# One change to a four-loop kernel: backward split moved to ScalarE and GpSimd, earlier logarithm, fewer spare matmuls, later waits in the experts

## The chip, the cores and the metric

The kernel runs on one core of a Trainium2 chip. The metric is the time of one execution in device microseconds; lower is better. A program's time is the median of several runs, and one more execution is profiled.

## What is computed

A first stage of shifted taps and eight residual stages after it, over 4 batches x 750 tokens x 64 features. 743 positions of each batch are left after the taps, and are held as 6 tiles of 124, or 744 columns. The stages are worked off in four loops over the batches. The change touches two of the loops: the third (attention with rotary embedding, a mixture of experts, attention, a tree of 255 nodes) and the fourth (a two-way selective scan, a mixture of experts). Of the reference, cut:

```python
# third loop's experts: top 2 of 8, gated
hh = silu(flat @ w1[e].T) * (flat @ w3[e].T)
out = out + weights[:, e:e + 1] * (hh @ w2[e].T)

# fourth loop: scan, forward and over the flipped sequence
dlt, Bp, Cp = split(x @ xW, [DTR, DTR + DS])
delta = softplus(dlt @ dtW + dtB)
dA = exp(delta[..., None] * A)
dBx = (delta * x)[..., None] * Bp[:, :, None, :]
h = a * h + bb                          # over t, for 128 channels x 16 states
y = einsum('bdn,bn->bd', h, c)          # then + Dp * x, gated, projected

# fourth loop's experts: top 2 of 8
h = gelu(einsum('bsd,dh->bsh', xn, W1[e]) + b1[e])
y = y + (einsum('bsh,hd->bsd', h, W2[e]) + b2[e]) * w_full[..., e, None]
```

## The kernel before

Every engine has a program of its own, written by hand in the order in which it runs; semaphores join them, and at the end of each part all engines meet. The program's `batches()` runs the whole stage for one batch after the other, so within the fourth loop nothing of one batch overlaps with the next.

**The scan** (`scan3_pe`, `scan3_act`, `scan3_dve`, `scan3_pool`) has two ways, forward ("f") and backward ("b"), each with buffers of its own (`WAYS[0]` in FB, `WAYS[1]` in tree_w; in the code `ahead` and `behind`). Ahead of the scans TensorE (PE) projects, ScalarE (ACT) empties PSUM. `low_rank(di)` empties the 4 rows `dl` and the 96 rows `bc` of a way; from `dl` PE projects the step size, `step(di)` empties that, and softplus makes `delta` of it: ScalarE takes Abs and Exp (L488, L490) and the logarithm (L495, for which it loads another table), VectorE (DVE) the small-value form (L500 to L505) and the choice between them (L511, L513). Meanwhile the 96 rows `bc` (B and C, three copies) are split into three bf16 parts by `split_rows_dve` on VectorE: L1651, L1653, L1655, L1657, L1659 in turn, each after the one before. PE multiplies the last buffer of parts with 0/1 selectors and so spreads one row of B or C over 128 partitions.

A step k of the 16 of one way is: PE spreads B (the drive, two matmuls of L2293, into one of two PSUM pairs, the third only once scan 0 is done); VectorE multiplies it by `dx` (L2450) and scans (L2455) with the decay that ScalarE made (L2365, Exp); PE spreads C (the reads, also L2293), ScalarE copies that to SBUF (L2373), GpSimd (POOL) multiplies it with the scanned states (L2395), and PE adds the product up in PSUM (L2302). Buffers of decay, scan and product come in twos: decay k and product k-2 must be over before their buffers are taken again. After the 16 steps of the forward way VectorE splits the backward `bc`, makes the backward `delta` and `dx`, closes the forward sum (L2406, L2409) and starts the backward steps.

`pe_fill(pe, us)` issues `int(us * 17)` spare bf16 matmuls of 128x128 (L416), which compute nothing that is used. In the scan they stand before the drives of step 0 (2.6 ahead of both ways, 5.5 more ahead of the backward way) and before the drives of step 2 (9.4 forward, 2.0 backward):

```python
if C is RD and i == 2:
    if di == 1:
        pe.wait_ge(S("a3_y"), past("a3_y") + 1)
    pe_fill(pe, (9.4, 2.0)[di])
```

**The experts** (`experts_pe`, `experts_act`, `experts_dve`) run in steps k = 0 to 2n-1: two halves of 372 columns, n tiles of hidden units (n = 11 in the third loop, "f1e", with a gate; n = 8 in the fourth, "f3e"). At step k PE does the up projection (L1678, L1679, L1680; twice with a gate), then spreads the routing weights (L1703), then, two steps late, the down projection of step k-2 (L1716, with L1719 for a bias). ScalarE takes the activation (L1731), VectorE multiplies (L1743 with a gate, L1749). When k is the last of a half, VectorE waits until PE has drained the half's sum and adds it to the result (L1757). Before the first step PE waits for both splits: `xsplit` (the tokens) and `wsplit` (the routing weights, again `split_rows_dve`). Ahead of these waits stand spare matmuls, or in the third loop's batches after the first the last units of the tree of the batch before (`side_pe`, `side_act`).

## Time and profile before

| | us |
|---|---|
| median of 3 runs | 3108.51 (3108.21 to 3110.03) |
| profiled execution, its own time | 3095.91 |
| its span, first to last instruction | 3094.1 |
| third loop's experts, first batch | about 1398.8 to 1437.9 of the span |
| fourth loop, four batches | from about 2335 to the end |
| busy share of the span, from the page | TensorE 87%, VectorE 60%, ScalarE 43%, GpSimd 20% |
| mean granted TensorE clock | 0.910 |

The profile is of one execution. Its page gives each engine's busy time, the chain that ended last and groups of instructions; the trace behind it gives single instructions with start, duration and what ended the idle time before them. Durations here come from that execution, and times are from the span's start. `DVEq`, `ACTq`, `PEq` are the sequencers' own steps, such as a drain that signals. The scan instruction is TENSOR_TENSOR_SCAN in the trace; in the order of a built program it is printed as SCALAR_TENSOR_TENSOR.

### The profile page before, as it was taken

The page shows a single profiled execution, that of the slowest core. Times are in us where ns is not written, and L with a number is a line of the kernel's source. Part 1 is how long each engine was busy: PE and PEld are TensorE (multiplying, and loading weights), DVE is VectorE, ACT ScalarE, POOL GpSimd, SP SyncE. Part 2 cuts the span into 40 slices and gives each one's busy share as a digit, 9 for nine tenths or more (in the row PEclk, how much of TensorE's full clock was granted, in tenths as well). Part 3 has the DMA queues.
Part 4 walks back from the last instruction along what each step waited for, and adds up shares of the span by engine and source line. Part 5 has one row for each costly group of instructions (what it writes and reads, how often), then busy time and mean ns, then how long its engine had stood idle before and what let it go on. Part 6 is the DMA issues. An engine that isn't in the chain of part 4 may idle for free.

```text
span 3094.1 us, 49508 instructions
## 1 busy us (share of the span) xinstructions
PE 2693.5 (87%) x19389; PEld 1696.3 (55%) x19389; DVE 1859.3 (60%) x3260; ACT 1317.3 (43%) x2545; POOL 608.0 (20%) x463
## 2 busy tenths in 40 slices
PE   7998888889888889889989889889898797887978
PEld 5554354565565566667545445445445475654746
DVE  6676781862763753355455456356336859678595
ACT  4444316325325334232364355355305545464453
POOL 2334400000000000000031222222263505234051
PEclk9899859699699799789999999999899999999999
DMA  4000000000000000010000000000000000000000
GB/s 151 6 1 1 1 1 2 1 2 1 1 2 1 1 2 1 1 40 17 1 1 1 0 1 1 1 1 1 1 0 1 1 4 1 1 4 1 4 1 4
DMA packets 11074, 20.45 MB, mean 7 GB/s; under 512 B 9449, under 2 KB 9689, under 8 KB 9945
## 3 DMA queue, kind: packets, MB, share of 16 engines
q1 hardware_dynamic: 10840, 17.29, 1.6%
q8 instruction: 152, 2.49, 0.3%
q14 instruction: 82, 0.67, 0.1%
HBM read 16.17 MB, written 0.76 MB: 5 GB/s over the span
## 4 chain that ended last, share of the span: by engine, by line
PE 47%; DVE 22%; DVEq 9%; issue 6%; ACT 5%; ACTq 2%; POOLq 2%; PEldq 2%; POOL 1%; PEld 1%; DMA 1%; SPq 1%
PE psum L416 7%; DVEq L2454 5%; DVE SCB L2455 4%; PE psum L1782 4%; PE psum L436 4%; DVE mx L1046 4%; PE psum L1783 3%; PE psum L999 3%; PE psum L982 3%; PE psum L455 3%; PE psum L934 2%; PE psum L1716 2%; PE psum L427 1%; PE psum L843 1%; ACT SCB L1033 1%
## 5 line engine op out<-in xcount | busy, mean ns | idle before, releaser
L416 PE MATMUL psum<-identb 128*128 128x128 bf16 x6497 | 429.8, 233 | 24.7 <-DVEq L2410 14.4
L416 PEld LDWEIGHTS psum<-identb 128*128 128x128 bf16 x6497 | 413.2, 106 | 52.8 <-issue 27.8
L2395 POOL TENSOR_TENSOR SCB<-SCB,FB 128x744 f32<-128x744 f32 x128 | 226.4, 1769 | 472.6 <-DVE SCB L2455 448.6
L1046 DVE TENSOR_REDUCE mx<-psum 124x2 f32<-124x248 f32 (+2 forms) x360 | 253.6, 754 | 51.2 <-PE psum L941 23.7
L1848 POOL TENSOR_TENSOR weights<-sx_all 124x512 f32<-124x512 f32 x24 | 31.6, 1315 | 1262.7 <-DVE sx_all L1804 1224.9
L1033 ACT ACTIVATE SCB<-psum 124x744 f32<-124x744 f32 x360 | 215.7, 650 | 98.7 <-PE psum L985 71.0
L1851 POOL TENSOR_TENSOR weights<-weights,sx_all 124x512 f32<-124x512 f32 x144 | 162.6, 1129 | 469.5 <-DVE sx_all L1804 281.2
L934 PE MATMUL psum<-FB 96*124 96x124 bf16 (+2 forms) x720 | 190.4, 343 | 51.2 <-DVE mx L1046 40.6
L2455 DVE TENSOR_TENSOR_SCAN SCB<-SCB,psum 128x743 f32<-128x743 f32 x128 | 217.8, 1701 | 10.4 <-issue 1.3
L1783 PE MATMUL psum<-tree_w,weights 127*124 127x512 f32 x384 | 207.1, 621 | 0.0
L2302 PE MATMUL psum<-SCB,weights 128*128 128x372 f32 x512 | 182.6, 478 | 16.3 <-POOL SCB L2395 16.3
L1796 ACT ACTIVATE sx_all<-psum,weights 124x64 f32<-124x64 f32 x744 | 162.6, 328 | 52.8 <-PE psum L1783 48.8
L982 PE MATMUL psum<-FB 99*124 99x372 bf16 x720 | 158.0, 303 | 19.5 <-ACT SCB L1033 11.0
L1804 DVE TENSOR_TENSOR sx_all<-psum,weights 124x512 f32<-124x512 f32 x99 | 67.9, 690 | 172.8 <-PE psum L1783 172.2
L402 ACT ACT_TABLE_LOAD x85 | 109.1, 1283 | 137.2 <-SPq L2704 102.3
L436 PE MATMUL psum<-FB,weights 64*128 64x372 f32 (+4 forms) x368 | 151.5, 550 | 16.9 <-ACTq L445 11.2
L1071 DVE COPY tree_w<-psum 128x372 f32<-128x372 f32 x32 | 17.5, 546 | 238.8 <-PEq L1004 238.8
L934 PEld LDWEIGHTS psum<-FB 96*124 96x124 bf16 x720 | 102.1, 157 | 104.3 <-DVE mx L1046 74.8
L982 PEld LDWEIGHTS psum<-FB 99*124 99x124 bf16 x720 | 88.0, 134 | 123.1 <-ACT SCB L1033 107.0
L2293 PE MATMUL psum<-Hb,selbn 96*128 96x372 bf16 (+2 forms) x512 | 104.8, 328 | 58.1 <-DVE SCB L2455 55.8
L770 POOL TENSOR_TENSOR SCB<-SCB,FB 128x744 f32<-128x744 f32 x64 | 112.8, 1763 | 175.2 <-DVE SCB L701 159.5
L443 ACT ACTIVATE FB<-psum 128x372 f32<-128x372 f32 (+4 forms) x164 | 74.0, 474 | 164.2 <-PE psum L427 73.8
(446 smaller groups left out, 5294.0 us busy)
## 6 DMA issues: line engine op xcount, KB each, us to landing
weights<-pack_dram SPq DMA_DIRECT2D x3, 1497.0 KB, 10.6
tree_w<-selectors_dram SPq DMA_DIRECT2D x1, 2048.0 KB, 9.1
tree_w<-w2s_dram SPq DMA_DIRECT2D x1, 2048.0 KB
tree_w<-w2s_dram SPq DMA_DIRECT2D x1, 2032.0 KB
tree_w<-ups_dram SPq DMA_DIRECT2D x1, 1920.0 KB, 7.9
vtok<-x_dram SPq DMA_DIRECT2D x8, 186.0 KB
tree_w<-selectors_dram SPq DMA_DIRECT2D x1, 960.0 KB, 4.6
weights<-pack_dram SPq DMA_DIRECT2D x1, 790.0 KB, 4.3
```

Of the source, the lines that this page charges most:

```text
L416: pe.matmul(PS[:, bank, 384:512], identb[:, :], identb[:, :], start=True, stop=True)
L436: pe.matmul(ps[0:rows, 0:CH], weights, src[:, cols(c)], start=True, stop=True).then_inc(A.full, 1)
L934: ins = pe.matmul(ps[0:P0, m, 0:wd], Q6[0:96, e * NH + n, tcols(i)], K6[0:96, n, kc * CH:kc * CH + wd], start=True, stop=True)
L982: ins = pe.matmul(ps[0:P0, m, 0:wd], K6[0:99, n, tcols(j)], Q6[0:99, e * NH + n, c * CH + off:(c + 1) * CH], start=True, stop=True)
L1033: act.activation(PT[ku % 4][:, :, 0:wd], ps[0:P0, :, 0:wd], ACT.Exp).then_inc(SB.free, 1)
L1046: dve.tensor_reduce(mx[:, e, 2 * p:2 * p + 2, kc, i], ps[0:P0, :, 0:wd], AX.X, ALU.max).then_inc(SA.free, 1)
L1783: pe.matmul(ps[0:P0, :], lower[0:127, tcols(t)], W2N[0:127, 1, 512 * m:512 * m + 512], start=False, stop=True).then_inc(S("f2_full"), 1)
L1796: ins = act.activation(RING[g % 3][:, d, :], TREE_BANKS[g % 2][0:P0, d * D:(d + 1) * D], ACT.Identity, scale=TREE_X[b % 2][:, t, 8 * m + d ...
L1851: pool.tensor_tensor(part_sum, part_sum, flat, ALU.add).then_inc(S("f2_added"), 1)
L2302: ins = pe.matmul(y[:, c, 0:CH], P("ident"), RC[i % 2][:, cols(c)], start=(i == 0), stop=(i == n - 1))
L2395: pool.tensor_tensor(RC[k % 2], RS[k % 2], CS[k % 2], ALU.mult).then_inc(S(f"a3{dn}_read"), 1)
L2455: dve.tensor_tensor_scan(fl(RS[k % 2]), fl(RA[k % 2]), fl(ps), 0.0, ALU.mult, ALU.add).then_inc(S(f"a3{dn}_scanned"), 1)
```

## The change

1. In the forward scan ScalarE and GpSimd split the backward `bc`; VectorE no longer does so between the scans. ScalarE has five new activations (k = 1, 2, 6, 7, 11 of the forward way), GpSimd two additions (before its products 3 and 8). ScalarE makes each part and its negative, masked copy (in `behind["dx"]`), GpSimd adds the copy to what is left. Two semaphores are new: `a3b_minus`, `a3b_rest`.
2. ScalarE takes the forward logarithm before it empties `low_rank(1)`, not after.
3. The spare matmuls before the forward step 2 are 6.6 in place of 9.4: 112 in place of 159.
4. In both experts PE waits for the split routing weights only before their first use, behind the first up projection, and in their place for ScalarE to have emptied the turned weights. VectorE takes the first half's sum at step n+2 and not at step n-1.

```diff
--- before.py
+++ after.py
@@ -88,7 +88,7 @@
 
 PER_BATCH = dict(
     a0_decay=16, a0_read=16, a0_scanned=16, a0_summed=16, a2_probs=6, a2_probs_used=6, a3_bc=2, a3_conv=2,
-    a3_delta=2, a3_dl=2, a3_split=2, a3_u=2, a3_xs=2, a3_y=2, a3b_decay=16, a3b_read=16, a3b_reads_free=16,
+    a3_delta=2, a3_dl=2, a3_split=2, a3_u=2, a3_xs=2, a3_y=2, a3b_minus=2, a3b_rest=2, a3b_decay=16, a3b_read=16, a3b_reads_free=16,
     a3b_scanned=16, a3b_summed=16, a3f_decay=16, a3f_read=16, a3f_reads_free=16, a3f_scanned=16, a3f_summed=16,
     f0_high=5, f0_mplaced=48, f0_parts=5, f0_probs_used=36, f0_stacked=2, f1_high=2, f1_mplaced=48,
     f1_parts=2, f1_probs_used=9, f1_rotated=2, f1_stacked=2, f1e_act=22, f1e_act_used=22, f1e_hidden=22,
@@ -1679,7 +1679,7 @@
             pe.matmul(out, EW[:, 1, o:o + 128], Xa[:, cols(c)], start=False, stop=False)
             return pe.matmul(out, EW[:, 2, o:o + 128], Xb[:, cols(c)], start=False, stop=True)
 
-        def experts_pe(pe, tag, n, w1, w3, sel, w2, b2, bank_empty=None):
+        def experts_pe(pe, tag, n, w1, w3, sel, w2, b2, weights_split, bank_empty=None):
 
 
             CA = chan(f"{tag}_up", singles(0, 2))
@@ -1700,6 +1700,8 @@
                     ps, w = CB.put()
                     if w > 0:
                         pe.wait_ge(CB.free, w)
+                    if k == 0:
+                        pe.wait_ge(S(weights_split), past(weights_split) + 1)
                     pe.matmul(ps[:, 0:CH], sel[:, t * 128:(t + 1) * 128], Hb[2][0:96, cols(c)], start=True, stop=True).then_inc(CB.full, 1)
                 if k >= 2:
                     i = k - 2
@@ -1734,6 +1736,14 @@
         def experts_dve(dve, tag, n, gated):
             CB = chan(f"{tag}_side", None)
             CY = chan(f"{tag}_y", None)
+
+            def take(c):
+                ps, w = CY.get()
+                dve.wait_ge(CY.full, w)
+                ts = slice(c * CT, (c + 1) * CT)
+                dve.tensor_tensor(of_batch(h_all)[:, ts, :], of_batch(h_all)[:, ts, :], ps[0:P0, 0:CT * D].rearrange("p (t n) -> p t n", n=D),
+                                  ALU.add).then_inc(CY.free, 1)
+
             for k in range(n * NC):
                 dve.wait_ge(S(f"{tag}_act"), past(f"{tag}_act") + k + 1)
                 src = SAr[k % 3]
@@ -1749,13 +1759,9 @@
                 dve.tensor_tensor(HH[k % 3], SAr[k % 3], ps[:, 0:CH], ALU.mult).then_inc(CB.free, 1)
                 dve.drain().then_inc(S(f"{tag}_hidden"), 1)
                 dve.sem_inc(S(f"{tag}_act_used"), 1)
-                if k % n == n - 1:
-                    c = k // n
-                    ps, w = CY.get()
-                    dve.wait_ge(CY.full, w)
-                    ts = slice(c * CT, (c + 1) * CT)
-                    dve.tensor_tensor(of_batch(h_all)[:, ts, :], of_batch(h_all)[:, ts, :], ps[0:P0, 0:CT * D].rearrange("p (t n) -> p t n", n=D),
-                                      ALU.add).then_inc(CY.free, 1)
+                if k >= n and k % n == 2:
+                    take(k // n - 1)
+            take(NC - 1)
             dve.drain()
 
         UNITS2 = 8 * T
@@ -1912,9 +1918,9 @@
             pe_turn(pe, H, W96, 96, "f1_w96")
             side_pe(pe, "f1_w96", 7.0)
             pe.wait_ge(S("f1_xsplit"), past("f1_xsplit") + 1)
-            pe.wait_ge(S("f1_wsplit"), past("f1_wsplit") + 1)
             pe.wait_ge(ups_split, 1)
-            experts_pe(pe, "f1e", KT1, UP1, UP3, selmoe, "f1_w2", None, tree_banks_empty)
+            pe.wait_ge(S("f1_w96T"), past("f1_w96T") + 1)
+            experts_pe(pe, "f1e", KT1, UP1, UP3, selmoe, "f1_w2", None, "f1_wsplit", tree_banks_empty)
 
         def ffn1_act(act):
             act_norm(act, 2 * T, "f1_n")
@@ -2285,7 +2291,7 @@
                             if C is RD and i == 2:
                                 if di == 1:
                                     pe.wait_ge(S("a3_y"), past("a3_y") + 1)
-                                pe_fill(pe, (9.4, 2.0)[di])
+                                pe_fill(pe, (6.6, 2.0)[di])
                             if w > 0:
                                 pe.wait_ge(S(f"a3{dn}_scanned") if C is RD else C.free, w)
                             for c in range(2):
@@ -2344,14 +2350,35 @@
                 act.drain()
 
             ahead, behind = WAYS
+
+            def split_behind(k):
+                r, tmp, of, parts = slice(0, 96), behind["tmp"], behind["dx"], behind["parts"]
+                if k == 1:
+                    act.activation(parts[0][r, :], behind["bc"][r, :], ACT.Identity)
+                    act.drain()
+                if k == 2:
+                    act.activation(of[r, :], parts[0][r, :], ACT.Identity,
+                                   scale=P("split1")[r, :]).then_inc(S("a3b_minus"), 1)
+                if k == 6:
+                    act.wait_ge(S("a3b_rest"), past("a3b_rest") + 1)
+                    act.activation(parts[1][r, :], tmp[r, :], ACT.Identity)
+                    act.drain()
+                if k == 7:
+                    act.activation(of[r, :], parts[1][r, :], ACT.Identity,
+                                   scale=P("split2")[r, :]).then_inc(S("a3b_minus"), 1)
+                if k == 11:
+                    act.wait_ge(S("a3b_rest"), past("a3b_rest") + 2)
+                    act.activation(parts[2][r, :], tmp[r, :], ACT.Identity)
+                    act.drain().then_inc(S("a3_split"), 1)
+
             gated(0, "f")
             low_rank(0)
             gated(1, "b")
             act_table(act, ACT.Exp)
             step(0, "f")
             softplus_act(act, ahead["t"], ahead["a"], "a3f_sp")
+            softplus_ln_act(act, ahead["a"], ahead["delta"], "a3f_sp")
             low_rank(1)
-            softplus_ln_act(act, ahead["a"], ahead["delta"], "a3f_sp")
             step(1, "b")
             act_table(act, ACT.Exp)
             for di, dn in enumerate("fb"):
@@ -2372,6 +2399,8 @@
                             act.wait_ge(S(f"a3{dn}_read"), past(f"a3{dn}_read") + i - 1)
                         act.activation(CS[i % 2].rearrange("p (c n) -> p c n", c=2), ps[:, :, 0:CH],
                                        ACT.Identity).then_inc(RR.free, 1)
+                    if di == 0:
+                        split_behind(k)
                     if di == 0 and k == 5:
                         act.activation(behind["a"], behind["t"], ACT.Abs)
                         act.drain()
@@ -2386,8 +2415,15 @@
 
         def scan3_pool(pool):
 
+            r, behind = slice(0, 96), WAYS[1]
             for dn in "fb":
                 for k in range(DS):
+                    if dn == "f" and k in (3, 8):
+                        n = 1 if k == 3 else 2
+                        src = behind["bc"] if k == 3 else behind["tmp"]
+                        pool.wait_ge(S("a3b_minus"), past("a3b_minus") + n)
+                        pool.tensor_tensor(behind["tmp"][r, :], src[r, :], behind["dx"][r, :],
+                                           ALU.add).then_inc(S("a3b_rest"), 1)
                     pool.wait_ge(S(f"a3{dn}_scanned"), past(f"a3{dn}_scanned") + k + 1)
                     pool.wait_ge(chan(f"a3{dn}_reads", None).free, past(f"a3{dn}_reads_free") + k + 1)
                     if k >= 2:
@@ -2432,7 +2468,10 @@
                 dve.sem_inc(S("a3_conv"), 1)
             for di, dn in enumerate("fb"):
                 w3, Z = f"a3{dn}_", WAYS[di]
-                split_rows_dve(dve, Z["bc"], Z["tmp"], "a3_bc", "a3_split", di + 1, Z["parts"])
+                if di == 0:
+                    split_rows_dve(dve, Z["bc"], Z["tmp"], "a3_bc", "a3_split", 1, Z["parts"])
+                else:
+                    dve.wait_ge(S("a3_split"), past("a3_split") + 2)
                 softplus_small_dve(dve, Z["a"][:, :], Z["dx"][:, :], mask8[:, :], f"a3{dn}_sp")
                 softplus_end_dve(dve, Z["t"][:, :], Z["delta"][:, :], Z["dx"][:, :], mask8[:, :],
                                  f"a3{dn}_sp").then_inc(S("a3_delta"), 1)
@@ -2473,8 +2512,8 @@
             pe_turn(pe, A, W96, 96, "f3_w96")
             pe_fill(pe, 4.0)
             pe.wait_ge(S("f3_xsplit"), past("f3_xsplit") + 1)
-            pe.wait_ge(S("f3_wsplit"), past("f3_wsplit") + 1)
-            experts_pe(pe, "f3e", NE, UPX, None, selbn, "f3_w2", "f3_b2")
+            pe.wait_ge(S("f3_w96T"), past("f3_w96T") + 1)
+            experts_pe(pe, "f3e", NE, UPX, None, selbn, "f3_w2", "f3_b2", "f3_wsplit")
 
         def ffn3_act(act):
             act_norm(act, 2 * T, "f3_n", ACT.Exp)
```

How the change moves instructions, at three places. The first is ScalarE in the fourth loop, first batch, from the forward step size on: the x2 rows of 4x372 and 96x372 are the backward `dl` and `bc`, L495 is the logarithm with its table. Before:

```order
L443 ACTIVATE FB<-psum,weights 128x372 x2
L488 ACTIVATE FB<-FB 128x744
L490 ACTIVATE FB<-FB 128x744
L443 ACTIVATE tree_w<-psum 4x372 x2
L443 ACTIVATE tree_w<-psum 96x372 x2
L495 ACT_TABLE_LOAD
L495 ACTIVATE FB<-FB 128x744
L443 ACTIVATE tree_w<-psum,weights 128x372 x2
L402 ACT_TABLE_LOAD
```

and now:

```order
L443 ACTIVATE FB<-psum,weights 128x372 x2
L488 ACTIVATE FB<-FB 128x744
L490 ACTIVATE FB<-FB 128x744
L495 ACT_TABLE_LOAD
L495 ACTIVATE FB<-FB 128x744
L443 ACTIVATE tree_w<-psum 4x372 x2
L443 ACTIVATE tree_w<-psum 96x372 x2
L443 ACTIVATE tree_w<-psum,weights 128x372 x2
L402 ACT_TABLE_LOAD
```

The load and the logarithm stand ahead of the emptying of `dl` and `bc`, for whose first half PE waits.

The second is VectorE between the last forward scan and the first backward step. Before:

```order
L2455 SCALAR_TENSOR_TENSOR SCB<-SCB,psum 128x743
L1651 CAST tree_w<-tree_w 96x744
L1653 SCALAR_TENSOR_TENSOR tree_w<-tree_w,weights 96x744
L1655 CAST tree_w<-tree_w 96x744
L1657 SCALAR_TENSOR_TENSOR tree_w<-tree_w,weights 96x744
L1659 CAST Hb<-tree_w 96x744
L500 TENSOR_SCALAR tree_w<-tree_w 128x744
L501 TENSOR_SCALAR mask<-tree_w 128x744
L503 TENSOR_TENSOR tree_w<-tree_w 128x744
...
L2409 TENSOR_TENSOR FB<-FB 128x744
L2450 TENSOR_TENSOR psum<-psum,tree_w 128x744
```

and now:

```order
L2494 SCALAR_TENSOR_TENSOR SCB<-SCB,psum 128x743
L500 TENSOR_SCALAR tree_w<-tree_w 128x744
L501 TENSOR_SCALAR mask<-tree_w 128x744
L503 TENSOR_TENSOR tree_w<-tree_w 128x744
...
L2445 TENSOR_TENSOR FB<-FB 128x744
L2489 TENSOR_TENSOR psum<-psum,tree_w 128x744
```

The five instructions of the split are gone; the softplus stands right behind the last scan.

The third is ScalarE in forward steps 1 and 2, and 5 and 6, of the change (L2392 the decay, L2400 the copy of the reads, L2405 the Abs that stood there before, the 96x744 rows are new):

```order
L2400 ACTIVATE FB<-psum 128x744
L2357 ACTIVATE tree_w<-tree_w 96x744
L2392 ACTIVATE SCB<-FB,nA 128x743
L2400 ACTIVATE FB<-psum 128x744
L2360 ACTIVATE tree_w<-tree_w,weights 96x744
L2392 ACTIVATE SCB<-FB,nA 128x743
...
L2400 ACTIVATE FB<-psum 128x744
L2405 ACTIVATE tree_w<-tree_w 128x744
L2392 ACTIVATE SCB<-FB,nA 128x743
L2400 ACTIVATE FB<-psum 128x744
L2364 ACTIVATE tree_w<-tree_w 96x744
L2392 ACTIVATE SCB<-FB,nA 128x743
```

Each new activation stands behind the copy of its step and ahead of the next decay; before, only the Abs and the Exp of the backward softplus (steps 5 and 8) stood in such places.

## Rows read from the trace of the kernel before

**Rows 1.** Timeline, ScalarE: start us, us, engine line op out<-in [idle before <-releaser]

```profile
2359.84 1.28 ACT L495 ACT_TABLE_LOAD   x1
2361.13 0.82 ACT L495 ACTIVATE FB<-FB 128x744 f32<-128x744 f32 x1
```

**Rows 2.** Timeline, TensorE, same stretch

```profile
2358.87 1.51 PE L436 MATMUL psum<-tree_w,weights 4*128 4x372 f32 x4 [0.77 <-ACTq L445]
2360.31 4.24 PE L416 MATMUL psum<-identb 128*128 128x128 bf16 x44
2364.34 1.17 PE L2293 MATMUL psum<-Hb,selbn 96*128 96x512 bf16 x6
2365.36 9.04 PE L416 MATMUL psum<-identb 128*128 128x128 bf16 x159
```

**Rows 3.** Timeline, VectorE, forward step 2

```profile
2374.75 0.94 DVE L2450 TENSOR_TENSOR psum<-psum,FB 128x744 f32<-128x744 f32 x1 [4.29 <-PE psum L2293]
```

**Rows 4.** Timeline, TensorE, the fill ahead of step 0 in the second batch

```profile
2549.00 2.63 PE L416 MATMUL psum<-identb 128*128 128x128 bf16 x44
```

**Rows 5.** Windows: stretch, its us, busy us of five engines, granted clock, DMA

```profile
2361.00:2362.00 1.00, 1.00 (x14) 1.00 (x12) 0.02 (x1) 0.99 (x3) 0.00 (x0) 0.53 0.00 0
```

**Rows 6.** Timeline, TensorE, a step of the forward scan

```profile
2385.35 0.81 PE L2293 MATMUL psum<-Hb,selbn 96*128 96x512 bf16 x4 [0.55 <-DVE SCB L2455]
```

**Rows 7.** Timeline, ScalarE, the same step

```profile
2385.33 0.92 ACT L2365 ACTIVATE SCB<-FB,nA 128x743 f32<-128x743 f32 x1 [0.95 <-DVE SCB L2455]
```

**Rows 8.** Timeline, GpSimd, the same step

```profile
2385.38 1.76 POOL L2395 TENSOR_TENSOR SCB<-SCB,FB 128x744 f32<-128x744 f32 x1 [0.84 <-DVE SCB L2455]
```

**Rows 9.** Timeline, VectorE, between the scans

```profile
2411.27 0.52 DVE L1651 CAST tree_w<-tree_w 96x744 bf16<-96x744 f32 x1
2411.87 2.31 DVE L1653 SCALAR_TENSOR_TENSOR tree_w<-tree_w,weights 96x744 f32<-96x744 bf16 x1
...
2414.89 0.99 DVE L1657 SCALAR_TENSOR_TENSOR tree_w<-tree_w,weights 96x744 f32<-96x744 bf16 x1
...
2416.61 0.55 DVE L500 TENSOR_SCALAR tree_w<-tree_w 128x744 f32<-128x744 f32 x1
...
2425.01 0.94 DVE L2450 TENSOR_TENSOR psum<-psum,tree_w 128x744 f32<-128x744 f32 x1
```

**Rows 10.** Timeline, GpSimd, the last forward product

```profile
2411.43 1.96 POOL L2395 TENSOR_TENSOR SCB<-SCB,FB 128x744 f32<-128x744 f32 x1 [0.85 <-DVE SCB L2455]
```

**Rows 11.** Timeline, TensorE, ahead of the backward step 0

```profile
2415.07 5.36 PE L416 MATMUL psum<-identb 128*128 128x128 bf16 x93
2420.28 1.11 PE L2293 MATMUL psum<-Hb,selbn 96*128 96x512 bf16 x6
```

**Rows 12.** Source view of L1678: idle before it, us and times, by releaser

```profile
  DVEq L1660: 3.6, 4
```

**Rows 13.** Timeline, TensorE, fourth loop's experts around the half

```profile
2512.58 0.33 PE L1678 MATMUL psum<-FB,expert_w 128*128 128x372 bf16 x1
...
2513.46 0.86 PE L1716 MATMUL psum<-weights,SCB 128*124 128x64 f32 x6
```

**Rows 14.** Timeline, TensorE, third loop's experts, first batch and start of the second

```profile
1398.75 0.32 PE L1678 MATMUL psum<-FB,expert_w 128*128 128x372 bf16 x1 [0.92 <-issue]
...
1399.69 0.32 PE L1703 MATMUL psum<-Hb,selmoe 96*128 96x372 bf16 x1
...
1417.41 0.76 PE L1716 MATMUL psum<-weights,SCB 128*124 128x64 f32 x6
...
1419.11 0.76 PE L1716 MATMUL psum<-weights,SCB 128*124 128x64 f32 x6
...
1421.69 0.76 PE L1716 MATMUL psum<-weights,SCB 128*124 128x64 f32 x6
...
1437.00 0.86 PE L1716 MATMUL psum<-weights,SCB 128*124 128x64 f32 x6 [0.26 <-DVEq L1750]
...
1627.42 0.32 PE L1678 MATMUL psum<-FB,expert_w 128*128 128x372 bf16 x1 [1.65 <-issue]
```

## The prediction

> **What bounds the kernel now.** I read the page first, for the engines' shares: no engine is full, TensorE's 87% is the most, so the question is which one is waited for in each stretch that the change touches. The fourth loop has four batches that run one after the other and look alike, so I then read the timeline of its first batch engine by engine, from the step size to the experts, and compared the other three with it at the places that matter. All sums are per batch first.
>
> In the steps of a scan VectorE is the bound: it multiplies and scans without a gap, 14 steps from 2374.75 to 2411.27 or 2.61 us a step [rows 3, 9], and the others wait for its scan: TensorE 0.55 us [rows 6], ScalarE 0.95 us [rows 7], GpSimd 0.84 us [rows 8]. At two places VectorE isn't the bound. Before the forward step 2 it stands idle for 4.29 us, until TensorE has run 159 spare matmuls and the drives behind them [rows 2, 3]. And between the scans it works alone, on the split and the softplus, while TensorE finished its drives for the backward way long before they are used [rows 9, 11]. In both experts TensorE is the bound, but for a gap at the start and one at the half [rows 12 to 14].
>
> **1. Fewer spare matmuls.** 47 of 159 go, at 9.04 / 159 = 0.057 us each [rows 2]: 2.67 us less. VectorE waited 4.29 us for them, so all of it would be gained: 2.67 us a batch, if TensorE started where it starts now.
>
> **2. Logarithm first.** It doesn't start there. TensorE waited 0.77 us for ScalarE to empty the backward `dl`, and only then projected the step size, ran 44 spare matmuls and the drives of steps 0 and 1, and began the 159 [rows 2]. In front of that `dl` ScalarE now has a table load of 1.28 us and a logarithm of 0.82 us [rows 1]. So TensorE's whole row moves 2.10 us later. VectorE gets its logarithm earlier, but that buys nothing. A drive can be used about 0.35 us after the modelled end of the spare matmuls ahead of it (2374.75 against 2365.36 + 9.04) [rows 2, 3], so that of step 0 comes at 2360.31 + 4.24 + 0.35 + 2.10 = 2367.0, where VectorE now begins step 0 at about 2365.2 (2374.75 less 4.29 and two steps): it will wait there. Steps 0 and 1 are over 5.2 us later, at 2372.2, and the 112 spare matmuls end after that in any case (2365.36 + 2.10 + 6.37 = 2373.8; 2374.4 before). Parts 1 and 2 together: 2.67 - 2.10 = 0.57 us gained a batch, 2.3 in four.
>
> The clock comes on top. In the first, third and fourth batch the 44 spare matmuls took about 4.2 us [rows 2], at a granted clock near 0.5 [rows 5], that is at the 1.2 GHz level; in the second batch 2.63 us [rows 4], at 2.4 GHz. TensorE will now stand idle about 2.9 us before the projection in place of 0.77, so I expect the lower level in all four: 4.24 - 2.63 = 1.6 us lost once. The bounds: 1.6 us gained in three batches if no clock falls (4.8), and 1.6 us more lost in each of the four if a second such stretch follows (6.4). I take the loss of 1.6, since it is what three of four batches show after a shorter idle time. Parts 1 and 2: 0.7 us gained in all.
>
> **3. The split leaves VectorE.** From the start of L1651 to that of L500 it took 2416.61 - 2411.27 = 5.34 us [rows 9]. Two things hold back part of this. First, TensorE: its spare matmuls end at 2420.4, and with the same 0.35 us the drive of the backward step 0 is there at 2420.8 [rows 11], against 2425.01 now [rows 9]: at most 4.2 us. Second, GpSimd. L1653 took 2.31 us while GpSimd had its last product, which itself took 1.96 in place of 1.76 us [rows 8 to 10]; the same form at 2414.89 takes 0.99, so 1.3 us of the 5.34 were a stall and not work. The product still starts at the same time, now under L500, L501 or L503, so I count the stall, 1.3 to 1.5 us, as staying: 5.34 - 1.4 = 3.9, and a little for GpSimd's product being held up in its turn and TensorE's last sum with it. I take 3.8 us, 15.2 in four batches. If the new instructions don't stall, TensorE's 4.2 stands, 16.8.
>
> The Trainium skill says in "SBUF — State Buffer", section "Who interferes with whom", that VectorE and GpSimd share a pair of ports as an exclusive lock, which VectorE wants for fast copies and scalar forms and for two SBUF inputs. By it L500, L501 and L503 do stall beside a product, and the sum is 15.2; by a reading of this row alone, where only a bf16 form is seen to stall, it would be 16.8.
>
> What the moved work costs elsewhere: five activations of 96x744 on ScalarE at about 0.82 us, as the logarithm, one a step, against 0.95 us idle [rows 1, 7]; the one of step 1 lies in the long wait ahead of step 2. A decay is ready about 2.5 us before its scan (it starts when the scan two before ends), so even a drain on top is hidden: nothing. Two additions on GpSimd, which I price as a product, 1.76 us each, against 0.84 us idle a step [rows 8]: GpSimd falls 0.9 us behind and catches up within two steps. A product ends 1.8 us after its scan, and may end 2.61 + 0.94 us after it, when the scan two steps later begins, which leaves 1.7 us. Only the first addition, while products 1 and 2 are still late from the wait, is tight; it may cost 0.1 us a batch. I count nothing. If the cover is gone (an addition of 4 us or more), each addition costs what it is over about 2.5 us.
>
> **4. The experts' start.** In the fourth loop TensorE waited 0.9 us in each of four batches for the split routing weights (3.6 in four) [rows 12]. Now three up matmuls go ahead of that wait. Six of them take 1399.69 - 1398.75 = 0.94 us from start to start [rows 14], three take 0.47: 1.9 us in four batches. In the third loop it is six: 0.94 us at most, where the wait was that long, 0.92 in the first batch and 1.65 in the second [rows 14]. In the other two the tree's work on ScalarE ends last, so I count nothing: 1.9 in all.
>
> **5. The half's sum.** VectorE stood still until TensorE had drained. In the fourth loop TensorE itself lost little, as its next down projection at 2513.46 could have come four matmuls or 0.63 us after 2512.58 [rows 13, 14], at 2513.2; with its own row 0.1 us shorter when it isn't broken up (0.86 against 0.76) [rows 13, 14] that is 0.34 us a batch, 1.4 in four. In the third loop the down projections at the half are 1421.69 - 1419.11 = 2.58 us apart, where the pace is 1419.11 - 1417.41 = 1.70 [rows 14]. Of the 0.88 us over, all may go or, if it is the drain alone, nothing; the drain stays but is the smaller part, since TensorE also waits for a bank that VectorE frees late, and I take 0.6. The wait of 0.26 at the end [rows 14], left over from VectorE's catching up, goes too for the most part: 0.8 us a batch, 3.3 in four. VectorE's addition of 0.35 us two steps later lies in its own slack.
>
> **The sum.** 0.7 + 15.2 + 1.9 + 1.9 + 1.4 + 3.3 = 24.4 us, from the profiled 3095.9 to 3071.5. The median of the runs is 3108.5, 12.6 us above the profiled execution; I take the same difference from it: **3084**.
>
> **The rivals.**
> *GpSimd and VectorE get in each other's way.* Each of the eight additions holds VectorE up for its whole 1.76 us, 14 us are given back, and 10 remain: 3098. Against it: under a product in the steps of the scan no VectorE instruction is longer, and VectorE has no gap while GpSimd is busy two thirds of the time [rows 8]. Chance 0.07. The Trainium skill warns of it in "Perfetto Trace Analysis", section "Optimizing Scalar/DVE Operations": because of the shared port, moving work between these two may not help.
> *The start is worth more.* ScalarE or the clock costs less than I think and the 47 spare matmuls count in full: parts 1 and 2 give 4 x 2.67 = 10.7 and more, in all 34: 3074. For it: where the clock doesn't fall, TensorE's row is 1.6 us shorter [rows 4]. Against it: the order of ScalarE's work, which is fixed. Chance 0.09.
> *The split's time comes back as a wait for TensorE.* If TensorE's 93 spare matmuls ahead of the backward way fall to the lower clock level, the drives come 2 us or more later, and half of part 3 is gone: 16 gained in all, 3092. It is inside the range. In this profile they ran at the higher level [rows 11]. Chance 0.10.
> *The change does not do what it says.* VectorE still ends up waiting for ScalarE's last part (step 11 of 16): then part 3 gives nothing, and 9 remain: 3099. Against it: 5 steps, 13 us, lie between. Chance 0.02.
> *Slower.* With fewer spare matmuls TensorE's clock falls to the lower level within the forward scan and stays there. TensorE works 2.61 - 0.55 = 2.06 us a step at the higher level [rows 6], 4.1 at the lower, so a step takes 1.5 us more; over the 13 steps behind the fill that is 20 us a batch, and with 24 gained before, 3108.5 - 24 + 78 = 3162. It turns into a loss once more than four steps a batch run so. Against it: the low stretch of the first batch was over when the 159 began, and 112 at full clock still stand there. Chance 0.03; another 0.02 for a loss that I don't see.
>
> **How the numbers follow.** My own case has 0.67. About 0.2% or 6 us is what a measurement of this kernel can tell from no change. The range goes from 3074 (no clock falls, no stall) to 3096 (the drives late, or a second low stretch in each batch); it leaves out most of the first, fourth and last rival. Faster by over 0.2%: all but the last, less a rest of cases that come out near 6 us: 0.91. Within: 0.04. Slower: 0.05.
>
> **What would show it.** Right: from the end of the last forward scan to L2489, the first backward multiplication, some 9.9 us in place of 13.7, with a stall under GpSimd's last product in L500 to L503; the idle time before forward step 2 down to about 2 us, but a new one of over 2 us before step 0; the forward projection of the step size some 2 us later against the start of the batch; GpSimd's two additions at about 1.8 us with no gap on VectorE behind them; no wait of TensorE for L1660 before the first up matmul. Wrong: VectorE's idle time in the forward steps 4 to 10, a softplus that waits for `a3_split`, a step 0 whose drive is not late, or the half's sum still followed by a gap on TensorE.

## The result, and the profile after

The changed kernel took 3066.8 us (median of four runs, 3055.2 to 3071.6), the kernel before 3108.4 beside it (four runs, 3106.8 to 3110.0): a ratio of 0.988, 95% interval 0.9852 to 0.9907, or 41.6 us less. The forecast was 24.4 us less, 3084, with a range that ended at 3074. The direction was right, the size wasn't, and the time lies outside the range. The profiled executions are 41.1 us apart, 3094.1 and 3053.0 us of span.

The first thing to ask is where the 41.1 us lie. The stretches are cut at the third loop's first matmul and at VectorE's first convolution of the fourth loop (L2427 before, L2463 after). Of the changed kernel, then of the one before; each line has the stretch, its length, the busy time of each engine, the granted clock of TensorE, and the DMA share and rate:

```profile
0.00:1292.20 1292.20, 1117.32 (x9250) 717.83 (x9250) 768.48 (x1365) 513.80 (x822) 145.33 (x95) 0.87 0.03 11
1292.20:2317.15 1024.95, 929.55 (x5225) 537.75 (x5226) 524.58 (x1136) 421.36 (x1185) 236.81 (x240) 0.95 0.01 5
2317.15:3053.00 735.85, 621.44 (x4728) 424.20 (x4726) 553.60 (x740) 397.72 (x559) 239.73 (x136) 0.95 0.01 2
```

```profile
0.00:1301.70 1301.70, 1128.60 (x9250) 725.76 (x9250) 767.97 (x1365) 513.91 (x822) 145.42 (x95) 0.86 0.03 11
1301.70:2344.40 1042.70, 940.85 (x5225) 539.61 (x5226) 524.75 (x1138) 421.42 (x1185) 236.11 (x240) 0.93 0.01 5
2344.40:3094.10 749.70, 624.02 (x4916) 430.96 (x4914) 566.54 (x760) 382.00 (x539) 226.42 (x128) 0.96 0.01 2
```

9.5 us were gained in loops 1 and 2, where the change touches nothing and both kernels have the same 9250 matmuls; 17.75 in the third loop, against 5.2 forecast; and only 13.85 in the fourth, against 19.2. So 41 is not the forecast's sum with one term too small: more than expected came from places where little or nothing was changed, and less from the loop where most was. In the first two stretches the granted clock of the changed kernel is the higher one, in the third it is the lower.

The fourth loop, step by step. First what came as forecast. Behind the last forward scan VectorE goes straight on with the softplus (first batch, VectorE; then GpSimd and TensorE in the same place):

```profile
2384.84 0.52 DVE L500 TENSOR_SCALAR tree_w<-tree_w 128x744 f32<-128x744 f32 x1
2385.28 2.10 DVE L501 TENSOR_SCALAR mask<-tree_w 128x744 uint8<-128x744 f32 x1
2387.45 0.93 DVE L503 TENSOR_TENSOR tree_w<-tree_w 128x744 f32<-128x744 f32 x1
...
2394.76 0.94 DVE L2489 TENSOR_TENSOR psum<-psum,tree_w 128x744 f32<-128x744 f32 x1
```

```profile
2353.50 1.76 POOL L2425 TENSOR_TENSOR tree_w<-tree_w 96x744 f32<-96x744 f32 x1
2355.22 3.48 POOL L2431 TENSOR_TENSOR SCB<-SCB,FB 128x744 f32<-128x744 f32 x2
2358.93 1.76 POOL L2431 TENSOR_TENSOR SCB<-SCB,FB 128x744 f32<-128x744 f32 x1 [0.23 <-DVE SCB L2494]
...
2385.00 1.97 POOL L2431 TENSOR_TENSOR SCB<-SCB,FB 128x744 f32<-128x744 f32 x1 [0.85 <-DVE SCB L2494]
```

```profile
2388.65 5.36 PE L416 MATMUL psum<-identb 128*128 128x128 bf16 x93
2393.85 1.11 PE L2299 MATMUL psum<-Hb,selbn 96*128 96x512 bf16 x6
```

From the start of L500 to L2489, the first backward multiplication, it is 9.92 us, and was 8.40 behind a split of 5.34 [rows 9]. From the end of the scan itself, VectorE's gap to the first backward multiplication went from 13.66 to 9.84 us, in each of the four batches. The stall is there too, as forecast: L501 takes 2.10 us under GpSimd's last product, which takes its 1.97 us as before [rows 10]. GpSimd's addition takes 1.76 us; GpSimd catches up within two products, and VectorE has no gap.

Then the start of the batch, where the forecast failed (TensorE from the forward projections on, then VectorE's rows with an idle time before them):

```profile
2329.74 1.11 PE L416 MATMUL psum<-identb 128*128 128x128 bf16 x17
2333.62 2.84 PE L436 MATMUL psum<-tree_w,weights 4*128 4x372 f32 x4 [2.77 <-ACTq L445]
2336.40 4.31 PE L416 MATMUL psum<-identb 128*128 128x128 bf16 x44
2340.55 1.11 PE L2299 MATMUL psum<-Hb,selbn 96*128 96x512 bf16 x6
```

```profile
2341.06 0.94 DVE L2489 TENSOR_TENSOR psum<-psum,FB 128x744 f32<-128x744 f32 x1 [4.28 <-PE psum L2299]
...
2348.27 0.94 DVE L2489 TENSOR_TENSOR psum<-psum,FB 128x744 f32<-128x744 f32 x1 [1.88 <-PE psum L2299]
```

VectorE now waits 4.28 us before step 0, where a wait of over 2 us was expected, and 1.88 us before step 2 in place of 4.29 [rows 3].

TensorE waits 2.77 us in place of 0.77, where about 2.9 was forecast. But the projection that follows takes 2.84 us where it took about 1.5 before [rows 2]: the lower level of the clock now lasts 6.8 us and takes in the projection as well as the 44 spare matmuls. It does so in all four batches. From VectorE's first convolution to the forward step 2 a batch took 30.4, 28.9, 30.6 and 30.3 us before and takes 31.1, 31.1, 31.1 and 31.3 now: 4.5 us lost in four, where 0.7 were to be gained.

In the experts TensorE's wait has moved and shrunk, from 0.91 us ahead of the first up matmul [rows 12] to this one ahead of the first use of the weights:

```profile
2468.98 0.33 PE L1705 MATMUL psum<-Hb,selbn 96*128 96x372 bf16 x1 [0.35 <-DVEq L1660]
```

### The profile page after: what moved, and what is told of

It is laid out like the page before. It is cut to its first block, busy times and chain, and to the rows that moved or that the text cites. A ratio compares the mean times of both kernels' runs of the same rounds, so it can differ in the third digit from the quotient of the medians.

```text
span 3053.0 us, 49136 instructions
## 1 busy us (share of the span) xinstructions
PE 2668.3 (87%) x19201; PEld 1679.8 (55%) x19201; DVE 1846.7 (60%) x3240; ACT 1332.9 (44%) x2565; POOL 621.9 (20%) x471
## 4 chain that ended last, share of the span: by engine, by line
PE 50%; DVE 22%; DVEq 9%; issue 6%; ACT 5%; ACTq 2%; POOLq 2%; POOL 1%; PEldq 1%; DMA 1%; SPq 1%; PEld 0%
PE psum L416 8%; DVE SCB L2494 4%; DVEq L2493 4%; PE psum L436 4%; DVE mx L1046 4%; PE psum L1788 4%; PE psum L999 3%; PE psum L982 3%; PE psum L1789 3%; PE psum L1718 3%; PE psum L455 3%; PE psum L934 2%; PE psum L427 1%; PE psum L843 1%; ACT SCB L1033 1%
## 5 line engine op out<-in xcount | busy, mean ns | idle before, releaser
L416 PE MATMUL psum<-identb 128*128 128x128 bf16 x6309 | 416.5, 233 | 10.3 <-DVE mx L1046 5.4
L416 PEld LDWEIGHTS psum<-identb 128*128 128x128 bf16 x6309 | 400.4, 105 | 38.7 <-issue 29.2
L982 PE MATMUL psum<-FB 99*124 99x372 bf16 x720 | 158.1, 303 | 19.4 <-ACT SCB L1033 10.7
```

Of the source, the lines that this page charges most:

```text
L416: pe.matmul(PS[:, bank, 384:512], identb[:, :], identb[:, :], start=True, stop=True)
L982: ins = pe.matmul(ps[0:P0, m, 0:wd], K6[0:99, n, tcols(j)], Q6[0:99, e * NH + n, c * CH + off:(c + 1) * CH], start=True, stop=True)
```

## The experiments

Three readings are told apart here. A: the forecast's terms have about their size, and the rest of the 41.6 us is a difference in how long TensorE's clock was at its lower level. B: the parts themselves are worth more. And of the start: what the logarithm, the spare matmuls and the clock each do to it. Every kernel was timed in turns with the kernel before; ratios are to that, with 95% intervals. "Low time" is the time for which TensorE had its lower level, added up from the clock records of the trace.

**The changed kernel again, twice.** No edit.

> The changed kernel itself once more, timed in turns with the kernel before on the chip that the other experiments ran on, where the kernel before took 3097.5 us in place of 3108. Theory A (parts worth some 24 to 30 us, the rest of the 41.6 us is a difference of the runs in how long TensorE's clock was at its lower level): 25 to 32 us below the kernel before, at granted clocks alike. Theory B (the parts are worth all of it): 38 to 44 us below it.

> The changed kernel a third time, beside the kernel before. Its two sets of runs stood 41.6 and 25.9 us below the kernel before. Theory A (a gain of 22 to 30 us and a draw of the clock on top that differs from set to set): 20 to 33 us below. Theory B (all of 41.6 is the change's): over 36.

Measured: 3074.7 us beside 3100.6, ratio 0.991 (0.9876 to 0.9944); and 3073.8 beside 3096.9, ratio 0.992 (0.9899 to 0.9941). 25.9 and 23.1 us less. B is out for the change as a whole: the last interval is 18 to 31 us, where B wanted over 36. The kernel before is also no number to within 2 us. Its first three runs agreed so, but the 89 later ones, in four sets, went from 3073.4 to 3119.3, with medians of 3096.9 to 3101.0. Even this spread doesn't quite explain the first set: its four runs all took 3106.8 us or more, which only 19 of the 89 did. The later sets ran on three chips, with medians that agree within 4.1 us; which chip the first set ran on, and whether it plays a part, isn't known. Within each kernel a run with a lower mean clock is longer: with one slope for all of them, over all runs, 2.4 us for each 0.001 of clock.

The profiled stretches, cut as above, low time in brackets:

| | loops 1 and 2 | third loop | fourth loop |
|---|---|---|---|
| before | 1301.7 (367) | 1042.6 (138) | 749.7 (54) |
| before, 2 us later (below) | 1295.4 (352) | 1034.5 (123) | 749.7 (54) |
| changed, first profile | 1292.2 (338) | 1024.9 (112) | 735.9 (75) |
| changed, second | 1309.0 (389) | 1028.5 (123) | 735.8 (75) |
| changed, third | 1300.6 (364) | 1036.4 (137) | 735.7 (75) |

The same code took from 1292.2 to 1309.0 us in loops 1 and 2, and the third loop differs by 11.5 us between two profiles of the same kernel. The fourth loop, in contrast, is the same within 0.2 us every time.

**A null edit.** The kernel before with 2 us of spare matmuls once, near its start:

```diff
-            pe_fill(pe, 2.7)
+            pe_fill(pe, 4.7)
```

> The kernel before with 34 more spare matmuls (2 us) once, near its start, which nothing else needs. It moves the whole program against whatever else sets the time at which TensorE's clock falls. Theory A (the place of the low stretches is not fixed by the program alone): median 0 to 4 us slower, with the same spread of some 40 us and the same fall of 2.3 to 2.4 us a 0.001 of clock; the profiled stretches with unchanged code differ by several us from those of the kernel before. Theory B (code that is not touched takes the same time in every run): 2 us slower at most, and every stretch behind the first as in the kernel before.

Measured: 3093.7 beside 3096.9, ratio 0.9986 (0.9964 to 1.0007), runs from 3080.3 to 3107.9. The profiled run was 14.4 us shorter than the first one of the kernel before, 6.3 of it in loops 1 and 2 and 8.1 in the third loop, and its fourth loop took the same 749.7 us (above). A holds for loops 1 to 3. For the fourth neither does: there the place of the low stretches is fixed by the program after all. The stretches (PE, PEld, DVE, ACT, POOL, clock, DMA):

```profile
1295.40:2329.90 1034.50, 935.47 (x5225) 539.29 (x5226) 525.47 (x1136) 420.63 (x1185) 236.05 (x240) 0.94 0.01 5
2329.90:3079.70 749.80, 624.03 (x4916) 430.98 (x4914) 566.76 (x760) 381.82 (x539) 226.34 (x128) 0.96 0.01 2
```

**The split, taken out of the changed kernel and put into the kernel before.** The edit is part 1 of the change, backward and forward:

```diff
-                if di == 0:
-                    split_rows_dve(dve, Z["bc"], Z["tmp"], "a3_bc", "a3_split", 1, Z["parts"])
-                else:
-                    dve.wait_ge(S("a3_split"), past("a3_split") + 2)
+                split_rows_dve(dve, Z["bc"], Z["tmp"], "a3_bc", "a3_split", di + 1, Z["parts"])
```

> The changed kernel with one part undone: VectorE again splits the backward bc between the scans, ScalarE's five activations and GpSimd's two additions are gone. Theory A (the forecast's terms have their forecast sizes; what the change gained beyond them, some 17 us, lies in stretches of the lower TensorE clock that fell elsewhere, most of it in code that the change does not touch): about 15 us slower than the changed kernel, 3082 against 3067, with L2489 coming 13.7 us after the end of the last forward scan. Theory B (the parts themselves are worth more than forecast): 20 us or more slower, 3087 or above.

> The kernel before with the split on ScalarE and GpSimd alone. Theory A: 3.8 us a batch, 15 us faster than the kernel before at the same granted clock; end of the last forward scan to L2489's counterpart 9.9 us. Rival (the two engines get in each other's way): 1 to 5 us faster.

Measured: without it 3091.5 beside 3097.5, ratio 0.9978 (0.9959 to 0.9997); alone 3080.6 beside 3100.6, ratio 0.9931 (0.9905 to 0.9957). In the profiles VectorE's gap between the scans is 13.66 us without it and 9.84 with it, in every batch of both pairs; the rest of a batch's scans doesn't move by over 0.4 us. That is 3.82 us a batch against 3.8 forecast, and the rival, in which the two engines get in each other's way, is out. But what the fourth loop gives for it isn't 15 us: 18.3 in the changed kernel (754.1 against 735.8), 5.9 in the kernel before (749.7 against 743.8), where the low time rose from 54 to 79 us.

By the medians the split is worth 20 us alone and 17 in the changed kernel (3091.5 against 3074). The first of these has an interval of 13 to 30 us, which holds the forecast 15.2. In the profiled pair behind it 10 of the 15.9 us lie in loops 1 to 3, which this edit doesn't touch.

**The experts, likewise.**

```diff
-            pe.wait_ge(S("f3_w96T"), past("f3_w96T") + 1)
+            pe.wait_ge(S("f3_wsplit"), past("f3_wsplit") + 1)
...
-                if k >= n and k % n == 2:
-                    take(k // n - 1)
+                if k % n == n - 1:
+                    take(k // n)
```

> The changed kernel with both experts as before (the wait for the split routing weights ahead of the first up matmul, the half's sum taken at step n-1). Theory A: 8 to 9 us slower, 3075, 5 us of it in the third loop. Theory B, the late wait and the late sum are worth more, in the third loop above all, where the profile gained 10.8 us over three batches and 5 were forecast for four: 15 to 20 us slower, 3082 to 3087.

> The kernel before with the two experts' edits alone. Theory A: 8.5 us faster than the kernel before (1.9 + 1.9 for the start, 1.4 + 3.3 for the half's sum), at the same granted clock; the stretches from the first to the last up matmul of the third loop 0.5 to 1.1 us shorter each, those from the end of the scans to the first up matmul of the fourth loop 1.2 us each. Theory B (undoing them in the changed kernel cost some 28 us, and giving them to the kernel before brings as much): 20 us or more faster. Which of the two holds tells whether the 28 us belonged to the experts or to a clock that fell otherwise.

Measured: without them 3096.0 beside 3097.5, ratio 1.0008 (0.9985 to 1.0031); alone 3080.5 beside 3100.6, ratio 0.9946 (0.9918 to 0.9974). Without them 21 to 22 us are lost by the medians (3096.0 against 3074.7 and 3073.8), and alone they bring 20 (3080.5 against 3100.6), where A had 8 to 9 us and B 15 to 20 and more. By themselves both speak for B, although the interval of the second, 8 to 25 us, holds A's 8.5 as well. The profile of the kernel without them says where the time goes: the fourth loop was low for 99 us in place of 75, and two batches' starts took 35.3 and 35.2 us where they had taken 31.1, in code that the experts' edit doesn't touch. From TensorE's first use of the routing weights to the first matmul of the attention behind the experts, the four batches of the third loop take 55.2, 57.8, 58.2 and 58.1 us before and 54.4, 56.7, 57.4 and 57.6 now. That is 3.2 us; the forecast for the half was 3.3. The kernel with the experts alone was profiled 14.9 us shorter than the kernel before: 1.7 in loops 1 and 2, 9.5 in the third loop, where the null edit gave 8.1, and 3.7 in the fourth. So the edits' own rows have about their forecast size, and the rest of the 20 us isn't in them; whether the edits also make low stretches rarer in the third loop isn't shown. The fourth loop's stretches from the end of the scans to the next batch are 5.3 us shorter in it (260.2 against 254.9); 3.3 were forecast. In the first and third batch, whose stretches are low for 6.8 us in both kernels, it is 1.1 and 1.0 us where 0.83 was forecast; the rest lies in the two batches in which low stretches moved.

**The start: both edits undone, the logarithm second, each edit alone.**

```diff
-            softplus_ln_act(act, ahead["a"], ahead["delta"], "a3f_sp")
             low_rank(1)
+            softplus_ln_act(act, ahead["a"], ahead["delta"], "a3f_sp")
...
-                                pe_fill(pe, (6.6, 2.0)[di])
+                                pe_fill(pe, (9.4, 2.0)[di])
```

> The changed kernel with 159 spare matmuls before the forward step 2 and the forward logarithm behind the backward low rank again. Theory A: within 3 us of the changed kernel (forecast 0.7 us for both together). Theory B, the start is worth its 47 matmuls in full: 10 us or more slower, 3077 or above.

> The changed kernel with the forward logarithm behind the backward low rank again, and 112 spare matmuls kept. Forecast's step on the logarithm (it sets TensorE's row 2.1 us later and buys nothing on VectorE): 2 us a batch faster than the changed kernel, 8 in four and up to 3 more where the clock no longer falls ahead of the drives, so 3056 to 3059. Rival (with the logarithm second VectorE's softplus ends later, and the start is bound by that): no change within 3 us, or slower.

> The kernel before with 112 spare matmuls in place of 159 before the forward step 2, nothing else. If the start's miss lies all in the logarithm: in the profile the stretch from the first convolution of a batch to the forward step 2 is 47 x 0.057 = 2.7 us shorter in every batch, 10.7 in four, 109.5 us in place of 120.2. Rival: fewer spare matmuls by themselves let the clock fall, and under 8 us are gained.

> The kernel before with the logarithm first, nothing else. The forecast's own terms (2.1 us a batch and 1.6 once for the clock): the four starts 10 us longer, 130.2 us. What the changed kernel showed against the version with the logarithm second (the clock is low for 6.8 us and catches the projection too): 13.9 us longer, 134 us. Rival (159 spare matmuls still hide it): under 3 us longer.

| | ratio | median, beside | start of the four batches | low time, fourth loop |
|---|---|---|---|---|
| both undone | 0.992 (0.9894 to 0.9947) | 3073.6, 3097.5 | 125.4 | 60 |
| logarithm second | 0.9891 (0.9861 to 0.9922) | 3061.6, 3097.5 | 110.8 | 58 |
| before + fewer spare matmuls | 0.9969 (0.9944 to 0.9994) | 3094.2, 3101.0 | 115.1 | 90 |
| before + logarithm first | 1.0081 (1.0058 to 1.0104) | 3126.3, 3101.0 | 148.1 | 113 |

With the logarithm second a start is 27.7 us in every batch, 3.4 less than in the changed kernel: 2.1 for ScalarE's order, and 1.3 for the projection, which is at the higher level again. 13.9 us in four; the forecast had 8.4 and 1.6. In the kernel that has this edit alone, the 47 fewer spare matmuls give 2.7 us, as forecast, in the first batch (30.4 to 27.7) and 2.6 in the fourth. In the second they give 1.2, as its start has a low stretch now and had none before. The third, 1.4 us longer, and the rest of the loop give the gain back, with 36 us more of low time, and its fourth loop is 2.1 us longer than before (751.8). With the two edits undone together the fourth loop takes 735.0 us against 735.8, one batch with a long start (34.4) in it: that pair alone would have said that the start was worth nothing.

The logarithm alone costs most, 25 us by the medians. TensorE's granted clock over the start of its first batch and of its second (34.0 and 38.0 us) shows what the second adds:

```profile
2332.20:2366.20 34.00, 29.66 (x278) 21.02 (x277) 21.68 (x24) 20.27 (x32) 1.77 (x1) 0.90 0.00 1
2526.20:2564.20 38.00, 34.52 (x278) 22.97 (x277) 21.72 (x25) 20.15 (x32) 1.77 (x1) 0.78 0.00 1
```

The 13 spare matmuls took 1.57 us there and the 12 projections behind them 5.75, in place of 0.90 and 4.28: an early low stretch, of 10.2 us, in front of the one of 6.8. VectorE waited for it behind the convolutions:

```profile
2532.05 1.57 PE L416 MATMUL psum<-identb 128*128 128x128 bf16 x13
2533.55 5.75 PE L436 MATMUL psum<-FB,weights 128*4 128x372 f32 x12
```

```profile
2538.44 0.54 DVE L1651 CAST Hb<-FB 96x744 bf16<-96x744 f32 x1 [4.41 <-ACTq L445]
```

This is the +4 us a batch that stands in the tables: all starts that are 4 us over their kernel's usual one have such a stretch.

**Versions with a better start.** First 85 spare matmuls in place of 112 with the logarithm second; then the 44 spare matmuls put into TensorE's wait for the backward `dl`, with 112, with 85, and with 85 and the logarithm second:

```diff
                 if di == 1:
-                    pe_fill(pe, 1.0, 6)
+                    pe_fill(pe, 3.6, 6)
...
-            pe_fill(pe, 2.6, 6)
             pe.wait_ge(A.free, A.n_put)
...
-                                pe_fill(pe, (6.6, 2.0)[di])
+                                pe_fill(pe, (5.0, 2.0)[di])
```

> The changed kernel with the logarithm second again and 85 spare matmuls before the forward step 2, not 112. With the logarithm second VectorE still stands 1.6 us before step 2 and no longer before step 0. Forecast from the row: 27 x 0.057 = 1.5 us a batch off the version with the logarithm second and 112, 6 us in four, if the clock does not fall; 3055 against 3061. Rival (with fewer spare matmuls the clock falls into the drives or the first steps): no gain, or a loss of up to 3 us a batch.

> The changed kernel with its 44 spare matmuls ahead of TensorE's wait for the backward dl (61 there in place of 17, none behind the projection of the backward step size). Theory: the part of the forecast that fell short is the start, because TensorE's idle time of 2.77 us before that projection leaves it at the lower clock level (projection 2.84 us in place of 1.5, spare matmuls 4.3 in place of 2.6), in every batch and for 6.8 us in place of 3.4. With the matmuls in the idle time the projection takes 1.5 us again, the drives of step 0 come 3.9 us earlier, VectorE's idle time before step 0 falls from 4.3 to 0.4 us and that before step 2 stays at 1.9: 3.9 us a batch, 15 in four, 3059. Rival (the clock falls for another reason, such as the waits ahead of this one): the spare matmuls are hidden, but the projection stays at 2.8 us, and 2.6 us a batch are gained, 10 in all.

> The same with 85 spare matmuls before the forward step 2 in place of 112: 1.5 us a batch more, 6 in four, 3053, if VectorE then stands idle before step 2 for some 0.4 us; rival: the lower clock level comes into the drives behind them, and nothing is gained.

> The changed kernel with the logarithm second, all 61 spare matmuls ahead of the projection of the backward step size and 85 before the forward step 2. If the idle time of TensorE were all that lets the clock fall there, it would not fall: starts of some 25 us a batch, 100 in four, against 26.2 with the matmuls behind the projection. If the clock falls at its time in the batch whatever stands there (as the version with the logarithm first suggests, where it fell behind the projection and not before): no better than 26.2 us a batch, and the low stretch lies in the spare matmuls before step 2.

| | ratio | median, beside | start of a batch |
|---|---|---|---|
| logarithm second, 85 | 0.9873 (0.9833 to 0.9912) | 3060.7, 3100.6 | 26.2 (one 30.2) |
| matmuls in the wait, 112 | 0.9873 (0.9849 to 0.9897) | 3060.9, 3096.9 | 28.0 |
| matmuls in the wait, 85 | 0.9862 (0.9836 to 0.9887) | 3059.3, 3096.9 | 26.5 (three 30.5) |
| the same, logarithm second | 0.9874 (0.9843 to 0.9905) | 3063.3, 3101.0 | 26.4 (two 30.4) |

With the matmuls in the wait the projection took 1.51 us again, and VectorE's idle time before step 0 was gone, as expected. But 3.1 us a batch were gained and not 3.9. The low stretch didn't go, it came 3 us later and shorter, and fell into the 112 spare matmuls, which took 7.70 us in place of 6.42 (TensorE, then VectorE's wait before step 2):

```profile
2347.13 3.57 PE L416 MATMUL psum<-identb 128*128 128x128 bf16 x61
2351.00 1.51 PE L436 MATMUL psum<-tree_w,weights 4*128 4x372 f32 x4 [0.31 <-ACTq L445]
...
2354.49 7.70 PE L416 MATMUL psum<-identb 128*128 128x128 bf16 x112
```

```profile
2362.55 0.94 DVE L2488 TENSOR_TENSOR psum<-psum,FB 128x744 f32<-128x744 f32 x1 [2.65 <-PE psum L2298]
```

So the expectation of the first was half right: a longer idle time there made the low stretch longer, but filling it didn't take the stretch away, and by the last of the four it doesn't matter which of the two the start has (26.4 against 26.2). Going from 112 to 85 took 1.5 us off the starts without an early low stretch, as forecast, but one and three starts now have such a stretch, and the medians fell by 0.8 and 1.6 us where 6 were forecast. All four have medians 11 to 15 us below the changed kernel's 3074; their intervals overlap, so none is shown to be the best.

**Putting them together.** If the clock were all that's added to the forecast's sum, the fourth loops of all kernels should follow from two things: the forecast's terms, and the low time that each profile shows. I take the terms as they stand in the prediction (spare matmuls -10.7 in four batches, logarithm +8.4, split -15.2, experts -1.9 - 1.4 = -3.3, 27 matmuls more -6.2) on top of the 749.7 us with 54 of low time, and 0.39 us for each us of low time more. That last factor is fitted, from these same profiles (fitted along with it the terms come out at about -11, +9, -13 and -5.4). The three kernels with matmuls moved into the wait aren't in the table, as the prediction has no term for that:

| | fourth loop | low time | sum |
|---|---|---|---|
| split alone | 743.8 | 79 | 744.1 |
| experts alone | 746.0 | 58 | 747.8 |
| fewer spare matmuls alone | 751.8 | 90 | 753.0 |
| logarithm first alone | 781.6 | 113 | 781.1 |
| changed (three profiles) | 735.7 to 735.9 | 75 | 737.0 |
| without experts | 754.4 | 99 | 749.9 |
| without split | 754.1 | 86 | 756.7 |
| start undone | 735.0 | 60 | 733.7 |
| logarithm second | 722.0 | 58 | 721.9 |
| the same, 85 | 720.2 | 70 | 720.4 |

Ten kernels over 61 us come out within 2.7 us, but for one at 4.5. The third loop goes the same way: over 17 profiles the time from its first matmul to the first one of `ffn2_pe` in the last batch is 6.2 us shorter with the experts' edits (5.2 forecast) and 0.48 us longer for each us of low time. In loops 1 and 2, with the same code in all, it is 0.31. The Trainium skill prices low time in "TensorE: Matmul & The Clock Gate", section "HAM oscillation — how this bites in real kernels", at 1 - 1.2/2.4, half of it. The traces show 0.31 to 0.48, below that; that a part of it falls where TensorE isn't waited for would explain this, but wasn't tested.

## Why the prediction was wrong

- **The step that failed is the last one, from the sum to the time.** "The median of the runs is 3108.5, 12.6 us above the profiled execution; I take the same difference from it" lets the two kernels differ by the edits' own terms alone. It puts at nothing, without a reason, the time for which TensorE's clock is low in loops 1 to 3. In the profiled pair 9.5 us of loops 1 and 2 and 12.5 of the third loop's 17.75 have no term behind them. Their low time was 29 and 26 us shorter, which at 0.31 and 0.48 us each (fitted, above) makes some 9 and 12 us. In the same set the kernel before took 3108.4 again, so the base came out there, but it is no constant: in 89 further runs its medians were 3097 to 3101, and single runs went over 46 us. The gain was 41.6 us in a set where the kernel before ran in the upper part of its spread and the changed one in the lower part of its own (3066.8; later 3074.7 and 3073.8). In the two other sets it was 25.9 and 23.1. That this is near the forecast gain of 24.4 is in part luck, as the misses below go both ways. The range of 22 us was made of the change's unknown costs alone, and held nothing for a spread that is twice as wide. What decides which of its patterns a run gets was not found, nor why the first set's four runs lay so close together.
- **Parts 1 and 2, the start.** Forecast 0.7 us gained, measured 4.5 lost in the profile. The terms 2.67 and 2.10 a batch hold: about -11 and +9 in four batches by the fit above. The term for the clock, 1.6 us "lost once", was mis-sized: the step said "I expect the lower level in all four", which came, but for 4.2 us of matmuls only. It came for 6.8 us, projection included, 1.3 us more in each batch and 5.3 in four. The bound for it ("a second such stretch", 1.6 more a batch) would have held it.
- **Part 3, the split.** 15.2 us forecast; 3.82 us a batch and so 15.3 in the gap between the scans. The stall under GpSimd's last product stayed with VectorE, now in L501, 2.10 us. By the lock that the Trainium skill describes in "SBUF — State Buffer", section "Who interferes with whom", a scalar form such as L501 can be held up beside a GpSimd instruction that has the ports. The trace agrees: 2.10 us here, and 0.54 for the forward L501, which stands ahead of the scans, where no product runs. The prediction's "L500, L501 and L503 do stall" was too wide for this row: L500 began 0.16 us before the product, and L503 after it. The GpSimd additions cost nothing that shows: the forward steps 2 to 15 of the first batch take 36.66 us in place of 36.60.
- **Parts 4 and 5, the experts.** Third loop: 1.9 + 3.3 = 5.2 forecast, 6.2 over all profiles. Fourth: 1.9 + 1.4 = 3.3 forecast, 5.3 in the kernel that has only this. TensorE's 0.35 us in front of L1705 is what is left of the 0.91. Of the extra 2 us, some 0.9 belongs to the two parts, if the batches with like low time (1.1 and 1.0 us, against 0.83) stand for all four; the rest goes with low stretches that moved. Which of the two parts gave the 0.9 wasn't tried.
- **What was missing** is a term for the clock in the rest of the loop. The fourth loop was low for 75 us in place of 54: 21 us more, and at 0.39 some 8 us back. 13.85 us were gained there where 19.2 were forecast; without the added low time it would have been about 22. This doesn't follow from any part alone: the split alone adds 25 us of low time, the spare matmuls alone 36, the logarithm alone 59, the three of them with the experts 21.
- Of the rivals, "the start is worth more" forecast 3074, about what the two later sets gave, but for a cause that isn't there: the start is worth less. The lower clock level that stays through the forward scan didn't come, nor did it reach TensorE's 93 spare matmuls: they took 5.36 us in each of the four batches, as before.

## What to carry to other kernels

Before costing a change of under 1%, look at how the time of the kernel before spreads over many runs and over which stretches, and compare two kernels on stretches that repeat themselves: here one loop repeats within 0.2 us while the loops ahead of it differ by 20. In a kernel whose TensorE works in bursts, add up for each profile the time at the lower clock level and put a price on it (here 0.3 to 0.5 us per us); an edit's own term can then be read although its total is off by 20 us. And undo or do each part alone in both directions: one part was worth 18 us in one kernel and 6 in the other, with the same 15.3 us in the rows.

## What the runs showed of the hardware

- The low stretches repeat exactly where a loop has settled (three profiles of the changed kernel: 75 us each, in executions whose loops 1 and 2 took 1292 to 1309 us), but moving a few instructions by 2 to 4 us changes how many there are: 54, 79, 90 and 113 us for four kernels that differ in one edit. The Trainium skill says in "TensorE: Matmul & The Clock Gate", section "Part 1: The HAM clock gate (the "warmup" mystery)", that the point at which the clock changes isn't tied to the start of a kernel. The spread in loops 1 to 3 agrees with that, and the fourth loop doesn't show it: it is the same though it begins 14.5 us (kernel before) and 20 us (changed kernel) apart.
- ScalarE's logarithm ahead of a 4-row copy, 2.1 us of work, made the whole program 25 us longer (ratio 1.0081, 1.0058 to 1.0104), and in the profiled pair the fourth loop 31.9 us: 8.4 by its row, and at 0.39 some 23 for 59 us more of low time.
